# A graph and expert-layer kernel: one sorted buffer for both halves of the first expert layer, routing cut into more pieces, rows stored by partition for the last stage

### Which function is being tuned?

```python
x = x + gnn0(layernorm(x))               # adjacency 256x256, gates
x = x + ffn0(layernorm(x))               # below
x = x + gnn1(layernorm(x))               # two graph layers, then LSTMs over windows of 1, 2, 3, 4 nodes
x = x + ffn1(layernorm(x))               # router of 8 experts, top 2, silu(x w1) * (x w3) then w2

def ffn0(x, W1, b1, Wg, bg, Wd, bd):     # HID = 512, E = 8
    H = gelu(x @ W1 + b1)
    probs = softmax(H @ Wg + bg); assign = argmax(probs)
    for e in range(8):
        out += where(assign == e, probs[:, e:e+1] * (H @ Wd[e] + bd[e]), 0)
```

### Which lines change?

Both halves share one sorted buffer of 72 tiles (18 groups). Tiles that the first half fills in part stay open, and rows of the second half go into them, so places are worked out with two offsets for each expert and an edge between them. The first 6 groups need the first half alone; the load of group 6 waits for the second half's scatter, and the first half is gathered after group 10. The scatters wait for the places alone and no longer for the table of experts. The ranks, the Exp and the table of the second half are made ahead of the layer's first experts' product. In the second expert layer the routing is cut into more and later pieces, the Exp table change moves from LSTM step 4 to step 7, the ranks from 4 to 8, and the second half's normalising goes from VectorE to ScalarE. The first rows are loaded before weights 4 to 7. The rows in expert_out lie by partition (each partition's 64 tokens in one stretch), and the last eight tiles are loaded, added and stored in two blocks of four.

```diff
-    NSLOT0 = -(-(NH + E - 1) // 4) * 4
+    NSLOT0 = -(-(NTILE + E - 1) // 4) * 4
+    CLOSED0 = (NH - E + 1) // 4 * 4
+    OPEN0 = NH + E - 1
...
-        sorted_in = [nc.dram_tensor(f"sorted_in{h}", [NSLOT0 * P, D], F32, kind="Internal").ap() for h in range(HALVES)]
-        sorted_out = [nc.dram_tensor(f"sorted_out{h}", [NSLOT0 * P, D], F32, kind="Internal").ap() for h in range(HALVES)]
+        sorted_in = nc.dram_tensor("sorted_in", [NSLOT0 * P, D], F32, kind="Internal").ap()
+        sorted_out = nc.dram_tensor("sorted_out", [NSLOT0 * P, D], F32, kind="Internal").ap()
...
-        NB2 = HALVES * NSLOT0 // 4
+        NB2 = NSLOT0 // 4
+        B2A, B2B = CLOSED0 // 4, -(-OPEN0 // 4)
...
-        Y_FIRST, IN_TILE, Y_TILE = 22, 27, 67
+        Y_FIRST, IN_TILE, Y_TILE = 22, 26, 66
...
-        both = [view(R1, i * 16 * D, 8, 2, D) for i in range(NF)]
-        y_in = [sem(f"y_in{i}") for i in range(NX)]
+        D3_BLOCKS = [(8 * i, 8) for i in range(NX - 1)] + [(NTILE - 8, 4), (NTILE - 4, 4)]
+        D3_OF = (range(NF), range(NF, len(D3_BLOCKS)))
+        both = [view(R1, t0 % NH * 2 * D, n, 2, D) for t0, n in D3_BLOCKS]
+        y_in = [sem(f"y_in{i}") for i in range(len(D3_BLOCKS))]
...
-        SCATTER_STEP = 10
+        SCATTER_STEP = 13
...
-            for half in range(HALVES):
-                first = half * B2H
-                if half > 0:
-                    sp.wait_ge(s_scat[0][half], 16 * NH)
-                    b2_half[0] = half
-                    for g in range(first, first + 2):
-                        b2_both(g, g // 2, g % 2)
-                b2_half[1] = half
-                run_pairs(sp, first + 2, first + B2H, b2_both)
+            run_pairs(sp, 2, B2A, b2_both)
+            sp.wait_ge(s_scat[0][1], 16 * NH)
+            run_pairs(sp, B2A, NB2, b2_both)
...
-            def d2_weights(g):
+            def d2_weights(g, first=0, end=8):
                 tile_list = tile_e[:, :, :].rearrange("a h s -> a (h s)")
                 _, er = nc.values_load_multi_w_load_instructions(
-                    tile_list[0:1, 8 * g:8 * g + 8], engines=[SP_ENGINE], min_val=0, max_val=E - 1,
+                    tile_list[0:1, 8 * g + first:8 * g + end], engines=[SP_ENGINE], min_val=0, max_val=E - 1,
                     skip_runtime_bounds_check_because="clamped to the last expert where it is computed")
-                for j in range(8):
+                for j in range(first, end):
                     if g > 0:
                         sp.wait_ge(d2_h, 8 * g - 7 + j)
                     elif j == 4:
                         sp.wait_ge(l_g, HALVES * gates_before[NL])
-                    sp.dma_start(wst[j], up_t[bass.ds(er[j], 1), :, :].rearrange("a p n -> p (a n)")).then_inc(d2_up_in[j], 16)
+                    sp.dma_start(wst[j], up_t[bass.ds(er[j - first], 1), :, :].rearrange("a p n -> p (a n)")).then_inc(d2_up_in[j], 16)
+            home = expert_out[PADS:PADS + 2 * TOK, :].rearrange("(p t k) d -> p t k d", p=P, k=2)
...
-                for i in range(NF):
-                    t0 = half * NH + 8 * i
-                    sp.dma_start(both[i], expert_out[PADS + 2 * P * t0:PADS + 2 * P * (t0 + 8), :].rearrange(
-                        "(t p k) d -> p t k d", p=P, k=2)).then_inc(y_in[half * NF + i], 16)
+                for i in D3_OF[half]:
+                    t0, n = D3_BLOCKS[i]
+                    sp.dma_start(both[i], home[:, t0:t0 + n, :, :]).then_inc(y_in[i], 16)
...
-            d2_weights(0)
+            d2_weights(0, 0, 4)
             sp.wait_ge(s_scat[1][0], 32 * NH)
             d2_load(0)
+            d2_weights(0, 4, 8)
...
-            pool.iota(pair_row[:, :], [[2 * P, NTILE]], base=PADS, channel_multiplier=2, allow_small_or_imprecise_dtypes=True)
+            pool.iota(pair_row[:, :], [[2, NTILE]], base=PADS, channel_multiplier=2 * NTILE, allow_small_or_imprecise_dtypes=True)
...
-                pool.wait_ge(r.tiles, half + 1)
+                pool.wait_ge(r.dest, half + 1)
                 if half == 0:
                     pool.wait_ge(zeroed, ZEROS)
-                rows, src = (sorted_in, XN[:, half * NH:(half + 1) * NH, :]) if layer == 0 else (expert_in, XR)
+                rows, src = (sorted_in, XN[:, half * NH:(half + 1) * NH, :]) if layer == 0 else (expert_in[half], XR)
                 for t in range(half * NH, (half + 1) * NH):
                     if (layer, half) == (0, 1):
-                        pool.wait_ge(b2_h, KH * 2 + 7 * (t - NH) // 8)
+                        pool.wait_ge(b2_h, 1 + 5 * (t - NH) // 8)
...
-                done = (half + 1) * B2H
+                done = (B2B, NB2)[half]
...
-                        pool.wait_ge(b2_h, KH * (B2H + 1) + 7 * i // 8)
+                        pool.wait_ge(b2_h, KH * (B2B + 1) + 5 * i // 8)
...
+            route_copies(0, rb, 1)
+            route_exp(0, rb, 1)
...
-                    if half > 0 and n == 4:
+                    if half > 0 and n == 7:
+                        route_exp(1, rd, 0)
+                    if half > 0 and n == 8:
                         route_copies(1, rd, 0)
...
+            def r_norm(g):
+                act.wait_ge(t_rstd, (NGH + g) // 2 + 1)
+                if g == 0:
+                    act.wait_ge(s_scat[1][0], 32 * NH)
+                for t in range(4 * g, 4 * g + 4):
+                    q = NH + t
+                    ins = act.activation(XR[:, t, 0:D], X[:, q, :], ACT.Identity, scale=RSTD[:, q:q + 1],
+                                         bias=NMR[:, q:q + 1])
+                ins.then_inc(rd.xn, 1)
...
+            rank(0, rb, 1)
...
-                    rank(0, rb, HALVES - 1)
                     pe.wait_ge(rb.ranks_sb, HALVES)
-                    pe.wait_ge(rb.tiles, 1)
+                    pe.wait_ge(rb.tiles, HALVES)
...
-                    if half > 0 and n == 4:
+                    if half > 0 and n == 8:
                         rank(1, rd, 0)
-                    if half > 0 and n == 8:
+                    if half > 0 and n == 10:
...
+            class SharedPlaces(Places):
+                def counts(self):
+                    w = self.w
+                    start, count, n, end, low, high, edge, base = (small[:, i, :] for i in range(8))
+                    opened, room, past = (carry[:, i, :] for i in range(3))
+                    dve.wait_ge(self.r.ranks_sb, self.half + 1)
+                    L(dve.tensor_tensor_scan(flat(w.cum), ones_row[:, 0:EH], flat(w.tot), 0.0, ALU.mult, ALU.add))
+                    L(dve.tensor_tensor(start, w.cum[:, :, 0], w.tot[:, :, 0], ALU.subtract))
+                    L(dve.tensor_tensor(count, w.cum[:, :, NH - 1], start, ALU.subtract))
+                    if self.half == 0:
+                        L(dve.tensor_scalar(base, count, -float(P), None, ALU.add))
+                        L(dve.tensor_tensor(w.w2, bcast(base, 2, NH), bcast(iota_t[:, :], 1, E), ALU.is_ge))
+                    else:
+                        L(dve.tensor_tensor(base, count, room, ALU.subtract))
+                        L(dve.tensor_tensor(w.w2, bcast(base, 2, NH), bcast(iota_t[:, :], 1, E), ALU.is_gt))
+                    L(dve.tensor_reduce(n, w.w2, AX_X, ALU.add))
+                    L(dve.tensor_tensor_scan(end, ones_row[:, 0:E], n, 0.0, ALU.mult, ALU.add))
+                    if self.half == 0:
+                        L(dve.tensor_tensor(low, end, n, ALU.subtract))
+                        L(dve.scalar_tensor_tensor(low, low, float(P), start, ALU.mult, ALU.subtract))
+                        L(dve.scalar_tensor_tensor(edge, n, float(P), start, ALU.mult, ALU.add))
+                        L(dve.scalar_tensor_tensor(room, n, float(P), count, ALU.mult, ALU.is_lt))
+                        L(dve.tensor_tensor_scan(past, ones_row[:, 0:E], room, 0.0, ALU.mult, ALU.add))
+                        L(dve.tensor_scalar(past, past, end[:, E - 1:E], None, ALU.add))
+                        L(dve.tensor_tensor(base, past, room, ALU.subtract))
+                    else:
+                        L(dve.tensor_scalar(end, end, past[:, E - 1:E], None, ALU.add))
+                        L(dve.tensor_tensor(low, opened, start, ALU.subtract))
+                        L(dve.tensor_tensor(edge, start, room, ALU.add))
+                        L(dve.tensor_tensor(base, end, n, ALU.subtract))
+                    L(dve.scalar_tensor_tensor(high, base, float(P), edge, ALU.mult, ALU.subtract))
+                    L(dve.tensor_tensor(high, high, low, ALU.subtract))
+                def places(self):
+                    w = self.w
+                    low, high, edge = (small[:, i, :] for i in (4, 5, 6))
+                    L(dve.tensor_tensor(w.w1, w.cum, w.tot, ALU.subtract))
+                    L(dve.tensor_tensor(w.w1, w.rank, w.w1, ALU.add))
+                    L(dve.tensor_tensor(w.w2, w.w1, bcast(edge, 2, NH), ALU.is_ge))
+                    L(dve.tensor_tensor(w.w2, w.w2, bcast(high, 2, NH), ALU.mult))
```

(117 more changed lines are left out.)

144 lines of the change are left out of this document (78 added, 66 removed).

### Where does the old version spend its time?

How to read it: one execution, slowest core, us unless ns; L and a number is a source line. 1 busy time by engine, 2 the same in 40 slices (tenths; PEclk the granted TensorE clock), 3 DMA queues, 4 the chain that set the end, 5 groups by cost and what they waited for, 6 DMA issues and landing times.

```text
span 1198.8 us, 18355 instructions
## 1 busy us (share of the span) xinstructions
PE 1055.3 (88%) x5740; PEld 760.1 (63%) x5741; DVE 587.2 (49%) x1703; ACT 543.3 (45%) x984; POOL 471.1 (39%) x779
## 2 busy tenths in 40 slices
PE   3878978599998989999898799996788999998990
PEld 2645433367776744564585346546778999998990
DVE  5854694211136435554765555434556434443544
ACT  3655774344442467665545566644323233232220
POOL 5121237154450630000131056631452777775751
PEclk9678999799999999999999899997999999998995
DMA  9940001143342200000000021105354777879767
GB/s 283 368 183 0 1 5 53 40 116 110 91 110 66 59 22 10 0 1 1 0 1 1 1 81 43 45 23 162 106 171 142 232 261 241 277 251 316 273 188 238
DMA packets 110149, 137.12 MB, mean 114 GB/s; under 512 B 12482, under 2 KB 79858, under 8 KB 110066
## 3 DMA queue, kind: packets, MB, share of 16 engines
q1 hardware_dynamic: 97266, 109.57, 28.5%
q0 software_dynamic: 12800, 26.50, 6.7%
HBM read 89.33 MB, written 46.69 MB: 113 GB/s over the span
## 4 chain that ended last, share of the span: by engine, by line
PE 72%; DVE 13%; POOL 5%; ACT 4%; issue 3%; DMA 3%; SPq 0%; DVEq 0%; POOLq 0%; ACTq 0%
PE bank L1239 15%; PE bank L1213 14%; PE bank L1220 9%; PE bank L1249 8%; PE bank L984 5%; PE bank L1100 5%; PE bank L1133 3%; POOL sorted_in L617 3%; PE bank L1161 2%; PE bank L942 1%; PE bank L1229 1%; PE bank L1150 1%; PE bank L953 1%; PE bank L1122 1%; PE bank L1142 1%
## 5 line engine op out<-in xcount | busy, mean ns | idle before, releaser
L1213 PE MATMUL bank<-sb_R,sb_wih_sb 128*128 128x512 f32 (+2 forms) x504 | 201.3, 550 | 6.9 <-ACT sb_R L869 5.7
L869 ACT ACTIVATE sb_R<-bank,sb_lb_sb 128x512 f32<-128x512 f32 (+2 forms) x252 | 152.4, 634 | 78.0 <-PE bank L1220 68.5
L640 POOL DMA_INDIRECT expert_out<-sb_R,sb_slot_row x144 | 140.6, 976 | 80.4 <-issue 30.9
L892 ACT ACTIVATE sb_R<-bank 114x384 f32<-114x384 f32 x144 | 70.7, 491 | 218.1 <-PE bank L1239 218.1
L1779 DVE TENSOR_TENSOR sb_R<-sb_R,bank 114x384 f32<-114x384 f32 x144 | 79.7, 554 | 174.9 <-PE bank L1249 171.4
L1213 PEld LDWEIGHTS bank<-sb_R,sb_wih_sb 128*128 128x128 f32 x504 | 96.2, 192 | 104.8 <-issue 74.9
L576 POOL TENSOR_TENSOR sb_ln_p<-sb_ST 128x8 f32<-128x8 f32 (+2 forms) x17 | 3.8, 222 | 307.6 <-DVE sb_ST L1442 196.3
L1249 PE MATMUL bank<-sb_BIG,sb_R 114*128 x864 | 121.9, 278 | 1.7 <-DVE sb_R L1738 1.7
L1239 PE MATMUL bank<-sb_xt,sb_BIG 128*114 128x128 f32 x864 | 110.0, 279 | 7.4 <-issue 3.8
L1220 PE MATMUL bank<-sb_R,sb_whh_sb 128*128 128x512 f32 (+2 forms) x288 | 111.2, 529 | 1.0 <-DVE sb_R L1720 1.0
L1249 PEld LDWEIGHTS bank<-sb_BIG,sb_R 114*128 114x128 f32 x864 | 109.2, 193 | 2.0 <-issue 1.8
(11 more groups left out here) (233 smaller groups left out, 1651.0 us busy)
## 6 DMA issues: line engine op xcount, KB each, us to landing
sb_BIG<-up_t SPq DMA_DIRECT2D x72, 342.0 KB, 6.1
sb_wih_sb<-up_t SPq DMA_DIRECT2D x36, 342.0 KB
sb_whh_sb<-up_t SPq DMA_DIRECT2D x36, 342.0 KB
sb_XS<-expert_in SPq DMA_DIRECT2D x18, 528.0 KB
expert_in<-sb_R SPq DMA_DIRECT2D x18, 512.0 KB, 5.9
sb_R<-expert_out SPq DMA_DIRECT2D x8, 1024.0 KB, 9.4
sorted_in<-sb_R SPq DMA_DIRECT2D x10, 512.0 KB, 5.9
sb_XS<-sorted_in SPq DMA_DIRECT2D x20, 256.0 KB, 3.4
```

Of the source, the lines that this page charges most:

```text
L640: pool.indirect_dma_start(out=expert_out, out_offset=bass.IndirectOffsetOnAxis(ap=slot_row[:, i:i + 1], axis=0), in_=yd[i // 8 % RING][:, ...
L869: act.activation(gb[s][k][:, 0:c], bank[4 * s + k][:, 0:c], funcs[k], bias=lb_sb[:, (p - 1) * GATES + k:(p - 1) * GATES + k + 1]).then_inc ...
L892: act.activation(sl[j % 2][0:HC, :], bank[2 + 2 * (j % 2)][0:HC, 0:KU * P], ACT.Silu).then_inc(d2_silu, 1)
L1213: mm = pe.matmul(bank[4 * s + k][:, 0:c].rearrange("p (w b) -> p w b", b=GH), wih_sb[:, p - 1, k * P:(k + 1) * P], xin, start=True, stop=( ...
```

### How fast was the old version?

| what | value |
|---|---|
| median of 3 runs | 1200.18 us |
| time of the profiled execution / its span | 1200.54 us / 1198.8 us |
| busy: PE, VectorE, ScalarE, GpSimd | 1055.3, 587.2, 543.3, 471.1 us |
| 226 to 390 us (first expert layer): PE busy | 157.47 us of 164 |
| 431 to 581 us (LSTM of the first half): PE busy | 148.82 us of 150 |
| 645 to 811 us (LSTM of the second half, with routing): PE busy | 153.88 us of 166 |
| 811 to 829 us (second expert layer begins): PE busy | 7.85 us of 18 |
| 829 to 1176 us (second expert layer): PE busy | 321.74 us of 347 (250.39 + 71.35) |
| 1176 us to the end: PE busy | 0 us |
| last scatter of the first half into expert_in starts | 801.82 us |

### What did the forecast say?

The prediction took TensorE's matmuls to bound nearly every stage the change touches, so removed matmuls count in full. Its terms, -14.9 - 3 - 1 + 4 - 8 - 8 - 3 - 3 = -37, gave 1163 us, between 1151 and 1180.

### Did it help?

The edit saved 3.0% of the run time.

The kernel went from 1200.32 us (median of 4, 1198.41 to 1201.18) to 1162.78 us (median of 4, 1161.98 to 1167.16): ratio 0.9697, 95% interval 0.967 to 0.9724, faster by 37.5 us. The profiled execution took 1161.98 us, its span is 1160.3 us. PE's busy time fell from 1055.3 to 1036.8 us.

What follows compares the result with a forecast made beforehand.

Steps and rivals of the forecast that it cites:

- 14.9 us less for the groups: First expert layer: 18 groups of four tiles in place of 20, at 7.44 us each, save 14.9 us.
- 1 us less for ranks and Exp taken out of the first group: First expert layer: ranks and Exp of the second half leave the first group, saving 1 us more.
- 4 us of stall for the second half's rows: First expert layer: group 6 needs the second half's scatter, some 46 us against about 43 on PE; 4 us given back.
- The layer's start: First expert layer's start: scatters wait for the places alone, table and gates come off that chain; 3 us saved.
- LSTM of the second half: PE waits 5.4 us for the mask and 5.7 for ScalarE's gates; smaller, later routing pieces take 8 us off.
- First rows of the second expert layer: Start of that layer: PE waits 9.4 us for rows loaded behind weights; loaded first, 8 us go.
- Less VectorE work in the second expert layer: That layer's first tiles: less work on VectorE saves 3 us.
- Last stage: Longer pieces for each partition, half-sized last blocks and the earlier add of the first half give 3 us.
- The way it could have ended slower: Second half's scatter lands far behind group 5, delaying later groups; more VectorE instructions lengthen LSTM steps: 1206 us; slower 0.04.

### Why was the prediction right, and where its terms were off?

The prediction was 1163 us and 1162.78 were measured, in the right direction for the right main reason. Its terms, however, missed by up to 5.5 us, some above and some below, and made up for each other; that the total came out within 0.3 us is luck.

- **Main cause: the first expert layer is bound by TensorE, and two groups of 7.44 us left it.** Foretold: 14.9 us less for the groups, 1 us less for ranks and Exp taken out of the first group, and 4 us of stall for the second half's rows, together 11.9 us less. The layer went from 160.5 to 148.7 us, 11.8 us less, and with this layer changed alone it took 148.9 us. That kernel as a whole took 1192.8 us, 8.0 us under the 1200.75 us of before, and lost 3.4 us elsewhere to one joined piece of routing. The stall measured 4.86 us, and slow matmuls behind it cost another 1.5 us (5.29 instead of 3.74 us): the group with the stall took 14.28 us and not 7.45, so the stall's term was 6.8 and not 4 us. With the scatter's pacing left out the stall fell to 1.92 us and the layer to 144.2 us. The first group made up for it: it went from 12.1 to 9.3 us where 1 us was foretold, and a group that took 8.6 us before takes 7.45.
- **The layer's start: 3 us foretold, 1.2 measured.** The scatters of the first half now wait for the rows' places alone, and the first one starts 3.07 us earlier (172.77 against 175.84 us). The step that failed is that the rest would follow at the same pace. The second scatter now takes 3.08 us instead of 1.25, and the last one starts only 1.1 us earlier. Even the 1.2 us are not firm: in the six further kernels, all with this edit, the layer's first transposes start at 220.1 to 221.5 us, against 221.0 before and 219.8 changed. So little of this term can be called shown.
- **LSTM of the second half: 8 us foretold, 9.3 measured.** With the routing put back on its old steps the stage took 166.5 us again, and the kernel 1173.8 us. TensorE stood idle for 12.1 us in this stage before and for 5.2 after; the other 2.4 us are matmuls that ran faster (granted clock 0.97 before, 0.99 after). What is left is mostly a wait of 3.79 us for ScalarE's copies of the ranks; ahead of them ScalarE has an Exp of 0.42 us with two table loads of 1.28 us. The Trainium skill, "ScalarE: Activation LUTs", section "What ACT_TABLE_LOAD costs", gives about 1283 ns for the load and about 1380 ns more for a drain at each switch. The trace agrees on the load; of the drain it shows nothing: the last gate ends at 657.93 us, the load starts at 657.94, and Exp starts at 659.24.
- **First rows of the second expert layer: 8 us foretold, 5.4 measured.** With the load of these rows put back behind the weights the gap ahead of the layer was 13.2 us (13.0 before, 7.6 changed) and the kernel took 1170.1 us. The mechanism was right and the size was off: taking a wait of 9.4 us away counts only down to the next thing that PE waits for. That is ScalarE's copy of the last LSTM rows, on which it now waits 4.01 us.
- **Less VectorE work in the second expert layer: 3 us foretold, 9.6 us gained in that stretch.** This is the worst-sized term, even without the 1.1 us that belong to the earlier add of the last stage. With the normalising back on VectorE and the routing in its old pieces the stretch took 348.2 us (348.9 before, 339.3 changed) and the kernel 1170.3 us. The stretch up to the ranks became 2.5 us shorter. Waits for VectorE near tile 30 were 4.5 us before and 1.7 after, and the wait for its add near the end went from 1.65 to 0.52 us. The sum had also left out the clock. Late in the layer, behind a wait of 3.76 us the next 24 up matmuls and the 6 down matmuls between them took 2.88, 1.49 and 2.02 us before. Behind one of 3.43 us they took 1.54, 0.83 and 1.48 us after: 2.5 us less. The granted clock of that 40 us window is 0.91 before and 1.00 after. Of its two levels, 1.2 and 2.4 GHz, 12 up matmuls in 2.88 us are the lower and in 1.48 us the upper. The Trainium skill, "TensorE: Matmul & The Clock Gate", section "Part 1: The HAM clock gate", names two states of this clock, 1.2 GHz and 2.4 GHz. The rows agree, 2.88 being close to twice 1.48. The clock differed between kernels that do the same work here: it was 0.96 with the LSTM routing put back and with the scatter's pacing left out, and the stretch 341.8 and 341.7 us. So up to 2.5 us of the 9.6 may be luck, and 6.5 to 9 us is what the normalising on ScalarE and the smaller pieces are worth together.
- **Last stage: 3 us foretold, about 2.4 measured:** 1.3 us after the last down product, and 1.1 us less wait of the last products for the add. The final adds now run 10.13 us on VectorE without a gap, so by the trace no faster load would shorten them. How much of the 1.3 us is the rows' layout and how much the smaller blocks was not separated.
- **The way it could have ended slower,** a scatter far behind group 5, did not come: it is 4.86 us behind, once, and later groups run at 7.44 us.

What stays open: with the layout and the last stage put back the kernel took 1171.5 us, 8.7 us above the changed one, and its stretches in code that it alters explain less than half of that: 1.3 us at the end and 2.2 us in the second expert layer. Why the second scatter of the first expert layer takes 3.08 us was not tried.

### What carries over to other kernels?

Where one engine is busy for 96% of a stage, count its work by groups: two groups less gave two group periods, less the wait that the new order brings in. Price a removed wait only down to the next one: 9.4 us taken away at the second expert layer's start gave 5.4, since another engine's copy then held the same start up for 4.0 us. Small pieces for the second engine can pay twice where it feeds the first, once in the wait and once in the clock behind it: in the LSTM they took away 6.9 us of waiting and 2.4 us of slow matmuls.

### What did the runs show of the hardware that was not expected?

- What a wait costs in clock does not follow its length. Late in the second expert layer the 30 matmuls behind the wait took 3.35 us from start to start behind 3.43 us, in the changed kernel. They took 5.0 us behind the shortest wait of all, 2.54 us (first rows loaded behind the weights), and also behind 3.95, 4.16 and 4.71 us, and 5.8 to 5.9 us behind 3.74, 3.76 and 4.04 us. So 0, 1.7 or 2.5 us were lost, in no order of the waits.
- The second indirect scatter behind the places took 3.08 us in the changed kernel and in all six variants, with VectorE busy beside it; in the kernel before, which starts at another point of VectorE's work, it took 1.25 us, and most later scatters take 0.96 us in all. The rows name no cause.
- The waits of 2.5 to 4.7 us late in the second expert layer, put down to "issue", come while the DMA engines are full: their mean busy share is 1.00 from 1050 to 1060 us in the changed kernel, at 404 GB/s, and 1.02 in the ten us after that, which hold the wait, when the rows of the last stage's first half and the next tiles' weights are loaded together. They are there before and after. That the loads make them is argued from the times, and was not tried.
